# Experts' routing weights spread by DMA and multiplied in by GpSimd, with the down product three pairs behind

### What does this kernel compute?

```python
logits = tokens @ router_weight.T                  # 32 experts
scores = sigmoid(logits); sfc = scores + router_bias
# 2 of 4 groups by the sum of their two best, then the 4 best experts in them
topk_w = scores[topk_idx]; topk_w = topk_w / (topk_w.sum(-1) + 1e-20) * 2.5
hidden = silu(tokens @ gate_w[e].T) * (tokens @ up_w[e].T)      # 64 wide, each expert e
mixed  = sum over the chosen e of topk_w[e] * (hidden @ down_w[e].T)
shared = (silu(tokens @ shared_gate_w.T) * (tokens @ shared_up_w.T)) @ shared_down_w.T
x = x + layernorm(mixed + shared)
```

### What was edited?

The weights, [32, 512] in float32 after a turn on TensorE, go to a DRAM scratch and come back by DMA as 16 tiles of [128, 512], each with two rows replicated over 64 partitions. GpSimd multiplies the gated activation by such a tile; VectorE then multiplies up by it, once for each pair. The spreading product, the bf16 split and its set-up are gone, and TensorE has two gate buffers, four up buffers and rings of four for gated and hidden. The down product runs three pairs behind, four sequences are unrolled, the routing is cut into shorter steps, and the input norm's statistics and the last layer norm move to other places in the order. In the attention stage seven semaphores are merged into two, with the same instructions in the same order.

```diff
-    p_g = [pb(f"p_gate{k}", [P, T]) for k in range(2)]
-    p_u = [pb(f"p_up{k}", [P, T]) for k in range(2)]
-    p_w = [pb(f"p_route{k}", [P, T]) for k in range(2)]
+    wT = sb("route_w_T", [EX, 2, T])
+    w_rep = sb("route_rep", [P, 2, ET, T])
+    SEQS = 4
+    R, RG = 4, 2
+    LAGD = 3
+    QUARTER = ET // 4
+    sg = sb("gated", [P, R, T])
+    hid = sb("hidden", [P, R, T])
+    p_g = [pb(f"p_gate{k}", [P, T]) for k in range(RG)]
+    p_u = [pb(f"p_up{k}", [P, T]) for k in range(R)]
...
+        def save_weights(s, b):                                    # SyncE
+            sp.wait_ge(w_copied.sem, w_copied.at(s))
+            for here in w_here:
+                sp.wait_ge(here.sem, here.at(s - 2))
+            sp.dma_start(route_scratch[b], wT[:, b, :]).then_inc(w_saved.sem, 16)
+        def spread_weights(s, b, n):
+            if n == 0:
+                sp.wait_ge(w_saved.sem, w_saved.at(s))
+                sp.wait_ge(weighted.sem, weighted.at(s - 2))
+            rows = route_scratch[b, PAIR * n:PAIR * (n + 1), :].unsqueeze(0).broadcast_to([EH, PAIR, T])
+            sp.dma_start(w_rep[:, b, n, :], rows).then_inc(w_here[n // QUARTER].sem, 16)
...
-                last = nc.tensor.matmul(p_m[0:NTE, j * P:(j + 1) * P],
-                                        wp[:, j, :, :].rearrange("p k e -> p (k e)"), ident_b[:, :],
-                                        start=True, stop=True)
+                last = nc.tensor.transpose(p_m[0:EX, j * P:(j + 1) * P], wt[:, j, :], ident)
...
-            pe.wait_ge(gated.sem, gated.at(s, n - 1))
+            pe.wait_ge(gated.sem, gated.at(s, n + 1 - RG))
...
-            pe.wait_ge(upped.sem, upped.at(s, n - 1))
+            pe.wait_ge(upped.sem, upped.at(s, n + 1 - R))
...
-        def spread_w(s, b, n):
-            if n == 0:
-                pe.wait_ge(w_copied.sem, w_copied.at(s))
-            pe.wait_ge(weighted.sem, weighted.at(s, n - 1))
-            nc.tensor.matmul(p_w[n % 2][:, :], pick[:, n, :], wT[:, b, :], start=True, stop=True)\
-                .then_inc(w_ready.sem, 1)
...
         def prepare(s, b, n):                                      # TensorE
+            if n == 2:
+                x_turn(s)
             if n == 3:
-                x_turn(s)
-            if n == 4:
                 route(s, b)
             if n == 12:
                 w_turn(s)
-        def finish(s, n, last_step=False):
-            if n < 2:
-                down(s, MT - 2 + n)
-            if n == 5:
+        def finish(s, b, n, last_step=False):
+            if n < LAGD:
+                down(s, b, MT - LAGD + n)
+            if n == 6:
                 turn_mixed(s, last_step)
...
+        with pe.Fori(0, NB // SEQS) as m:
+            for b in range(SEQS):
+                s = SEQS * m + b
                 for n in range(MT):
                     gate_up(s, b, n)
-                    if n < ET:
-                        spread_w(s, b, n)
-                    if n >= 2:
-                        down(s, n - 2)
-                    prepare(s + 1, 1 - b, n)
-                    finish(s - 1, n)
+                    if n >= LAGD:
+                        down(s, b, n - LAGD)
+                    finish(s - 1, (b - 1) % SEQS, n)
+                    prepare(s + 1, b + 1, n)
...
-        def split(s):                                              # VectorE, 5 operations
...
         def multiply_up(s, b, n):
             dve.wait_ge(up_ready.sem, up_ready.at(s, n + 1))
-            dve.wait_ge(gated.sem, gated.at(s, n + 1))
-            dve.wait_ge(down_done.sem, down_done.at(s, n - 2) if n >= RHID else
-                        down_done.at(s - 1, MT - 1 if n == 0 else MT))
-            nc.vector.tensor_tensor(hid[:, n % RHID, :], p_u[k][:, :], sg[:, k, :], ALU.mult)\
+            if n < ET:
+                dve.wait_ge(weighted.sem, weighted.at(s, n + 1))
+            else:
+                dve.wait_ge(gated.sem, gated.at(s))
+            k = slot(b, n, R)
+            dve.wait_ge(down_done.sem, down_done.at(s, n + 1 - R))
+            nc.vector.tensor_tensor(hid[:, k, :], p_u[k][:, :], sg[:, k, :], ALU.mult)\
                 .then_inc(upped.sem, 1)
-        def weigh(s, n):
-            dve.wait_ge(upped.sem, upped.at(s, n + 1))
-            dve.wait_ge(w_ready.sem, w_ready.at(s, n + 1))
-            nc.vector.tensor_tensor(hid[:, n % RHID, :], hid[:, n % RHID, :], p_w[n % 2][:, :], ALU.mult)\
-                .then_inc(weighted.sem, 1)
...
         def prepare(s, n):                                         # VectorE
             if n == 0:
-                x_stat(s)
-            if n == 2:
                 x_normalize(s)
...
+            if n == 14:
+                x_stat(s + 1)
         def finish(s, n):
-            if n == 11:
-                out_stats(s)
             if n == 13:
+                out_stats(s)
+            if n == 15:
+                out_normalize(s)
+            if n == 16:
                 add(s)
...
+        def weigh(s, b, n):                                        # GpSimd
+            pool.wait_ge(gated.sem, gated.at(s, n + 1))
+            if n % QUARTER == 0:
+                pool.wait_ge(w_here[n // QUARTER].sem, w_here[n // QUARTER].at(s))
+            k = slot(b, n, R)
+            nc.gpsimd.tensor_tensor(sg[:, k, :], sg[:, k, :], w_rep[:, b % 2, n, :], ALU.mult)\
+                .then_inc(weighted.sem, 1)
...
+                    if n < ET:
+                        weigh(s, b, n)
+                    if n == 13:
+                        rstd(s - 1, 1, fo_stats, fo_rstd)
+                    if n == 14:
+                        rstd(s + 2, 0, x_stats, x_rstd)
```

More of the change, by code:

```diff
@@ L1286, in layer1_attention @@
     o_comb = signal("vector", "o_comb", 4 * HG, 4)
[L1287 to L1293, removed]
+    h_moment = signal("vector", "h_moment", 3, 3)
+    H_SUM, H_CENT, H_VAR = 1, 2, 3
+    h_scaled = signal("gpsimd", "h_scaled", 4, 4)
+    H_SQ, H_EPS, H_RSTD, H_NORM = 1, 2, 3, 4
     h_turned = signal("tensor", "h_turned", 1, 1)
@@ L1479, in turn_heads @@
         def turn_heads(s, last_step):
-            pe.wait_ge(h_norm.sem, h_norm.at(s))
+            pe.wait_ge(h_scaled.sem, h_scaled.at(s, H_NORM))
             if not last_step:
@@ L1737, in sum_heads @@
             dve.wait_ge(o_comb.sem, o_comb.at(s))
-            dve.wait_ge(h_cent.sem, h_cent.at(s - 1))
-            nc.vector.tensor_reduce(hm[:, :], og[:, :, :], AX.X, ALU.add).then_inc(h_sum.sem, 1)
+            dve.wait_ge(h_moment.sem, h_moment.at(s - 1, H_CENT))
+            nc.vector.tensor_reduce(hm[:, :], og[:, :, :], AX.X, ALU.add).then_inc(h_moment.sem, 1)
         def center_heads(s):
-            dve.wait_ge(h_sum.sem, h_sum.at(s))
+            dve.wait_ge(h_moment.sem, h_moment.at(s, H_SUM))
             nc.vector.scalar_tensor_tensor(out=og[:, :, :], in0=hm[:, :].unsqueeze(2).broadcast_to([P, TJ * VH, VD]),
                                            scalar=-1.0 / VD, in1=og[:, :, :], op0=ALU.mult, op1=ALU.add)\
-                .then_inc(h_cent.sem, 1)
+                .then_inc(h_moment.sem, 1)
         def head_var(s):
-            dve.wait_ge(h_sq.sem, h_sq.at(s))
-            dve.wait_ge(h_norm.sem, h_norm.at(s - 1))
-            nc.vector.tensor_reduce(hv[:, :], sq[:, :, :], AX.X, ALU.add).then_inc(h_var.sem, 1)
+            dve.wait_ge(h_scaled.sem, h_scaled.at(s, H_SQ))
+            dve.wait_ge(h_scaled.sem, h_scaled.at(s - 1, H_NORM))
+            nc.vector.tensor_reduce(hv[:, :], sq[:, :, :], AX.X, ALU.add).then_inc(h_moment.sem, 1)
         def read_heads(s):
@@ L1833, in square_heads @@
         def square_heads(s):
-            pool.wait_ge(h_cent.sem, h_cent.at(s))
-            nc.gpsimd.tensor_tensor(sq[:, :, :], og[:, :, :], og[:, :, :], ALU.mult).then_inc(h_sq.sem, 1)
+            pool.wait_ge(h_moment.sem, h_moment.at(s, H_CENT))
+            nc.gpsimd.tensor_tensor(sq[:, :, :], og[:, :, :], og[:, :, :], ALU.mult).then_inc(h_scaled.sem, 1)
         def scale_heads(s):
-            pool.wait_ge(h_var.sem, h_var.at(s))
+            pool.wait_ge(h_moment.sem, h_moment.at(s, H_VAR))
             hold(pool)
[L1841 to L1844, removed]
+            nc.gpsimd.tensor_scalar(hv[:, :], hv[:, :], 1.0 / VD, LN_EPS, ALU.mult, ALU.add).then_inc(h_scaled.sem, 1)
+            pool.wait_ge(h_scaled.sem, h_scaled.at(s, H_EPS))
+            nc.gpsimd.tensor_tensor(hv[:, :], hv[:, :], minus_half[:, :], ALU.pow).then_inc(h_scaled.sem, 1)
+            pool.wait_ge(h_scaled.sem, h_scaled.at(s, H_RSTD))
             nc.gpsimd.tensor_tensor(og[:, :, :], og[:, :, :], hv[:, :].unsqueeze(2).broadcast_to([P, TJ * VH, VD]),
-                                    ALU.mult).then_inc(h_norm.sem, 1)
+                                    ALU.mult).then_inc(h_scaled.sem, 1)
         def rest1(s):
@@ L1912, with layer1_experts @@
 W2_PARTS = [("ident", P), ("gate", MT * P), ("up", MT * P), ("down", MT * D), ("router", EX), ("bias", EX),
```

(163 more changed lines are left out.)

38 lines of the change are left out of this document (9 added, 29 removed).

### What does the profiler show before the change?

One profiled execution on the slowest core, in us unless ns is written; L12 is line 12 of the kernel. 1 busy time (PEld: TensorE's weight loads), 2 busy tenths in 40 slices (PEclk: granted clock), 3 DMA queues, 4 the chain that ended last, 5 costly groups with the idle time before them and its releaser, 6 DMA issues. The chain is left out here.

```text
span 4289.0 us, 52924 instructions
## 1 busy us (share of the span) xinstructions
PE 3652.1 (85%) x12710; PEld 1296.7 (30%) x12710; DVE 3506.0 (82%) x5399; ACT 2350.1 (55%) x3591; POOL 2102.1 (49%) x1358
## 2 busy tenths in 40 slices
PE   4888878788787887788885899999999969999999
PEld 1222222222222222222222233333333334444444
DVE  3999999999999999999961778888888857677766
ACT  3676566665666656666551366666666623333332
POOL 3887888878888788887861112222222210000000
PEclk7999889999899998999897689999998979999999
DMA  3111111111211111111111111111111100000000
GB/s 134 55 41 64 60 65 58 41 55 60 65 60 45 50 62 68 60 40 50 64 55 54 61 52 58 42 50 60 46 45 60 49 12 6 5 5 5 5 8 8
DMA packets 109163, 201.83 MB, mean 47 GB/s; under 512 B 12206, under 2 KB 35646, under 8 KB 108510
## 3 DMA queue, kind: packets, MB, share of 16 engines
q1 hardware_dynamic: 108894, 199.49, 14.0%
HBM read 161.22 MB, written 37.29 MB: 46 GB/s over the span
## 5 line engine op out<-in xcount | busy, mean ns | idle before, releaser
L1009 POOL TENSOR_TENSOR state<-state,c_rep 128x1024 f32<-128x1024 f32 x512 | 1203.8, 2360 | 353.6 <-DVE state L854 352.0
L854 DVE TENSOR_TENSOR_SCAN state<-decay,p_drive 128x1024 f32<-128x1024 f32 x512 | 1170.6, 2286 | 57.2 <-DVE p_drive L846 19.5
L1692 DVE TENSOR_REDUCE row_max<-p_scores 128x1 f32<-128x512 f32 x1088 | 685.7, 679 | 157.3 <-PE p_scores L1438 155.3
L1586 ACT ACTIVATE probs_T<-p_scores_T 128x512 f32<-128x512 f32 x1024 | 563.8, 597 | 340.9 <-PE p_scores_T L1456 336.2
L687 ACT ACTIVATE decay<-dt_rep,a_neg 128x511 f32<-128x511 f32 x1030 | 670.8, 711 | 83.8 <-DVE state L854 80.0
L846 DVE TENSOR_TENSOR p_drive<-dtu_rep,p_b 128x1024 f32<-128x1024 f32 x512 | 627.0, 1225 | 64.4 <-DMA dtu_rep<-dt_scratch 20.9
L450 PE MATMUL p_y<-state,w 128*32 128x512 f32 x2064 | 607.6, 671 | 39.8 <-DVE u L818 39.8
L1438 PE MATMUL p_scores<-k_stack,q_stack 72*128 72x512 bf16 x1088 | 453.3, 429 | 31.9 <-DMA q_stack<-q_k_scratch 19.6
L1456 PE MATMUL p_scores_T<-q_stack,k_stack 75*128 75x512 bf16 x1024 | 413.9, 414 | 53.8 <-DMA q_stack<-minus_max_parts 42.2
L439 PE MATMUL p_b<-b_parts,pick_b 128*128 128x512 bf16 x514 | 213.2, 415 | 264.5 <-DVE p_drive L846 264.3
L706 ACT ACTIVATE ffn_raw<-p_ffn,w 128x512 f32<-128x512 f32 x208 | 142.5, 685 | 506.8 <-PE p_ffn L510 264.1
(11 more groups left out here) (231 smaller groups left out, 4822.9 us busy)
## 6 DMA issues: line engine op xcount, KB each, us to landing
c_rep<-c_scratch SPq DMA_DIRECT2D x136, 256.0 KB, 3.1
dt_rep<-dt_scratch SPq DMA_DIRECT2D x132, 256.0 KB, 3.2
dtu_rep<-dt_scratch SPq DMA_DIRECT2D x132, 256.0 KB, 3.0
k_stack<-q_k_scratch SPq DMA_DIRECT2D x216, 96.0 KB
q_stack<-q_k_scratch SPq DMA_DIRECT2D x216, 96.0 KB
dt_scratch<-dt_dtu SPq DMA_DIRECT2D x34, 512.0 KB, 3.4
q_k_scratch<-q_k_parts SPq DMA_DIRECT2D x36, 384.0 KB, 2.8
w<-w_in SPq DMA_DIRECT2D x1, 4456.0 KB, 14.5
```

What stands on the lines that cost most here:

```text
L854: nc.vector.tensor_tensor_scan(flat(pair(hs, j)), flat(pair(dA, j)), flat(p_dr[:, :, :]), 0.0, ALU.mult, ALU.add).then_inc(scanned.sem, 1)
L1009: nc.gpsimd.tensor_tensor(pair(hs, j), pair(hs, j), crep[:, j % NG0, :].unsqueeze(1).broadcast_to([P, 2, T]), ALU.mult)\
L1586: nc.scalar.activation(pt[:, i % RP, :], p_st[i % 2][:, :], ACT.Exp).then_inc(exped.sem, 1)
L1692: nc.vector.tensor_reduce(mx[:, j, h:h + 1], p_s[i % 3][:, :], AX.X, ALU.max).then_inc(maxed.sem, 1)
```

### How long did it take before?

| | |
|---|---|
| time, median of 3 runs | 4288.95 us (4280.74 to 4293.13) |
| profiled execution | 4290.78 us, its span 4289.0 us |
| TensorE busy over the span | 3652.1 us (85%) |
| VectorE busy over the span | 3506.0 us (82%) |
| GpSimd busy over the span | 2102.1 us (49%) |
| VectorE busy in 3800:4000 us, within the experts' stage | 138.43 us of 200 |
| GpSimd busy in the same 200 us | 10.14 us |
| in the state space stage: a replicated load of 256 KB from DRAM scratch, issue to landing | 3.1 us |
| same stage: a store of 512 KB to DRAM scratch, issue to landing | 3.4 us |

### What was expected?

The prediction took TensorE to bound the experts' stage and summed 56 - 12 - 3 - 3 = 38 us to 45 us if the stalls stay small, taking 43 us. Predicted time 4246 us, range 4224 to 4282.

### What happened to the run time?

Change in run time: -0.36%.

The median went from 4289.67 to 4275.99 us (20 runs each); the ratio is 0.9964, with a 95% interval of 0.9953 to 0.9976. The change gains 0.36%, about 15 us (the medians differ by 13.7); 43 us was forecast.

A forecast was written before the change was run, and what follows sets the result against it.

The forecast's parts named there:

- 43 us was forecast: Whole kernel: gain taken from a sum of 38 us to 45 us if the stalls stay small; predicted time 4246 us.
- TensorE bounds the stage: Experts' stage: TensorE busy 200.00 of 200 us at granted clock 1.00, VectorE 139.83 us, so only TensorE's queue counts.
- the spreading product's removal: TensorE, experts' stage: 0.22 us saved of each 2.80 us period, 256 products, 56 us in all.
- GpSimd keeps up in the steady state: Experts' stage: GpSimd's added 128x512 product takes 1.27 us against a new period of 2.58 us, so it fits.
- The turn of the weights in float32: Experts' stage: turning the routing weights in float32 costs about 3 us more.
- the first sequence's weights on their way out to DRAM and back: Start of experts' stage: one wait, about 3 us beyond what the rings bridge.
- 8 to 16 us for TensorE's stalls at the ends of sequences: Sequence ends, up to the input turn at pair 2: 0.5 to 1 us of TensorE stall for each sequence.
- the lateness of pair 15: Sequence end: GpSimd waits at pairs 13 and 14 for VectorE's statistics, putting pair 15 about 4.5 us late.
- The way to the other side that was on record: GpSimd's product slows to 2 us, sequence ends stall some 4 us, clock falls: about 4310 us; slower given 0.07.

### Why the gain was a third of the forecast

**Right: TensorE bounds the stage, and the spreading product's removal is worth some 55 us to it.** A pair went from 2.80 to 2.58 us. (A turn here is the transposition of a sequence's input on TensorE, once for each sequence; the time from one to the next is the length of a sequence.) Moving the turn of the next input one pair later brought sequences of 45.98 us where the kernel before has 49.35: 3.37 us each, 50.6 us over the 15 intervals between second and last turn.

**Right: GpSimd keeps up in the steady state.** Its product took 1.29 us (1.27 was taken from the kernel before) in a period of 2.58 us. The turn of the weights in float32 cost what was forecast, 0.44 us for each sequence where the bf16 one held TensorE 0.22 us, 3.5 us in all.

**There, but made up for by savings: the start.** A loss of 3 us was forecast for the first sequence's weights on their way out to DRAM and back. GpSimd's first product did wait for their load, and at the second turn TensorE waited 4.18 us, 3.2 more than at an ordinary one; with GpSimd's three products cut to four columns that wait was 1.57 us, so part of it is the work behind the load. First turn to second took 26.20 us, 1.1 less than before, but it holds one pair less, as the turn moved from pair 3 to pair 2. With the turn at pair 3 again it took 27.27 us, 0.1 less than before: the bf16 split is gone (TensorE waited 7.90 us for the first weights where it had waited 9.40), and so are the spreading products. The set-up took 0.8 us less.

**Wrong, and the step that failed: 8 to 16 us for TensorE's stalls at the ends of sequences.** They cost 32.3 us between second and last turn (15 x 3.37 = 50.6 possible, 18.3 realised) and 5.5 us more at the end of the stage. The sum was also taken too high by its own terms: 56 less 8 to 16 less 3 less 3 is 34 to 42 us, and 43 needs stalls below 8. The place was named rightly, the turn of the next input, and so was the lateness of pair 15: its product on VectorE began at 3776.27 us in one sequence end, 9.64 us behind that of pair 13 and not two pairs of 2.58, which is 4.5 us late, as forecast. Most of the cost that followed was not in the sum:

1. Twelve ordinary turns wait 0.94 to 1.06 us each. An ordinary sequence is 1.24 us longer than the 45.98, and this part stands in the 8 ordinary intervals and in the 4 behind a long wait: 12 x 1.24 = 15 us. That is near the forecast, but the forecast had only half of its cause, the late pair 15 (GpSimd takes two statistics ahead of it). The other half is that VectorE's operations are held up beside GpSimd's products: the addition took 1.26 us instead of 0.69, the input's norm 2.09 instead of 1.11, the last norm 1.43 instead of 1.11, 1.9 us in sum on the chain to the turn. With GpSimd's three products around the turn cut to four columns the ordinary wait was 0; with GpSimd's input statistic moved behind its product of pair 15 it was 0 too (that also took away 0.9 of the 1.9 us, so that the shares of the two causes stay open). The Trainium skill states this under "GPSIMD Engine Reference", section "Key points": GpSimd shares its SBUF interfaces with VectorE and contends with instructions in a two-port mode or with two SBUF inputs. The trace agrees for the addition, which has two SBUF inputs: it went from 693 to 1113 ns on average, and the product with a PSUM operand stayed at 685. The norm, on one tensor and per-partition scalars, went from 340 to 522 ns; no row shows its mode.
2. The three returns of the loop weren't in the sum. There the wait is 3.3 to 3.5 us and the interval loses 3.8 us, 11 us in all. Behind ScalarE's table load of 1.28 us two of GpSimd's products run back to back, under which the last norm takes 2.97 us, and VectorE stands some 2 us before its first product. The pause is what counts: with GpSimd's three products cut to four columns the last norm took 1.11 us there, and TensorE still waited 2.5 to 4.2 us, as VectorE stood the longer. With eight sequences unrolled one such wait was left, of 2.5 us, and the stage took 9.5 us less. The kernel before loads the table at its returns as well. VectorE was idle 3.19 us there ahead of the first product, but 3.06 us at the sequence starts between them too, so that no pause can be told, and TensorE didn't wait.
3. Behind each wait of over 3 us TensorE's clock fell: 0.68 granted in the 4 us after the turn, with two matmul instructions in 1.92 us (the lower level) instead of 1.02. The four intervals behind such waits lose 1.5 us beyond an ordinary one, 6 us. A shorter gap did it too in one place: with the statistic moved, the clock was 0.65 behind a wait of 1.91 us, and 1.00 behind waits of 1.73 and 1.32.
4. At the end of the stage nothing is left to hide pair 15's lateness: TensorE waited 2.41 us for it and ran the last down products at the lower level (granted 0.58), in 3.70 us where four such instructions took 1.88 just before; the end got 5.5 us longer. With the input statistic moved it got 3.8 us shorter again. The rest of the 5.5 us is not taken apart.

The sum 15 + 11 + 6 is the 32 us. The way to the other side that was on record, a GpSimd product of some 2 us and a stall of 4 us at every sequence end, had the contention mostly on the wrong engine: GpSimd's product took 1.29 us on average, and it was VectorE's operations that stretched.

**The main cause of the missing gain is TensorE's wait at the input turn, one pair earlier than VectorE's chain can serve it**: with the turn and the router product put one pair later on TensorE and ScalarE and nothing else changed, the experts' stage took 774.5 us instead of 803.4, and the kernel 4244.2 us (0.9884 of before, 0.9852 to 0.9916) instead of 0.9964. The stage then gains 42.8 us over the kernel before, about the 43 us that were forecast for the whole change.

**Left open:** why VectorE stands at the return. It isn't a fixed cost: with the three products cut, VectorE reached the first return earlier and stood 4.66 us. In that run the last packets of the 4 MB of weight loads ended at 3683.87 us, a packet of 8 KB on the instruction queue began at 3683.88, and VectorE restarted at 3686.16. At all 13 returns of the changed kernel and its four variants such a packet begins 2.1 to 2.3 us ahead of VectorE's restart, which fits a fetch of instructions. That the loads hold it up is not shown: with the input statistic moved, the packet at one return began at 3870.33, while the loads kept the DMA engines full until 3872. The trace doesn't say whose packet it is, and no run took the loads away. The Trainium skill ("Advanced Engine Details and Errata", section "ISA Cache") says that a sequencer holds 32 KB of instructions in two lines; no run here shows that.

### What carries over to other kernels?

When work goes to an engine that shares SBUF access with another, price the other engine's operations again: one on two SBUF tensors took almost the partner's whole duration more here (283 to 1354 ns beside a product of 1.27 us). A product moved off the bound engine freed most of its time here only once the hand-over to that engine, one for each sequence, had slack again, so follow the longest chain through the sequence's end and the loop's return, and leave a pair of slack there before tightening the order. The gaps of over 3 us on TensorE cost 1.5 us more than themselves here, with the lower clock behind them.

### What did the runs show of the hardware that was not expected?

- VectorE's comparison of 128x128 on two SBUF tensors takes 283 ns alone and 1354 ns when it starts just behind the start of a GpSimd product of 1.27 us: it ends 0.1 us after that product. The timeline of the kernel after:

```profile
3801.78 1.27 POOL L2438 TENSOR_TENSOR gated<-gated,route_rep 128x512 f32<-128x512 f32 x1 [1.31 <-ACT gated L2180]
3801.84 1.35 DVE L2316 TENSOR_TENSOR equal_kth<-allowed,best 128x128 f32<-128x128 f32 x1
```

- It works the other way as well, and the one that began first kept its time: at the loop's return shown above the addition began 0.16 us ahead of GpSimd's product and took its 0.67 us, and the product took 1.63 us.
- At a loop's return VectorE stood still for 2 to 4.7 us (2.03 to 2.26 in the kernel after, up to 4.66 with the three products cut) with nothing in the trace that it waited for, and ScalarE loaded a table that it held already (1.28 us).
